# First MLP product kept in four PSUM banks and scaled in place, one plan of taps for all chunks, and an earlier load of silu's table

### What is the reference?

```python
x = x + tanh(g_xattn) * attention(layernorm(x), ctx)          # 16 heads of 64
x = x + tanh(g_ffn)   * mlp(layernorm(x))

def mlp(x, w1, conv_w, conv_b, w2):        # x: 512 tokens x 512, hidden size 2048
    h = bit_linear(x, w1)                  # tokens rounded to 8 bits, weights to -1, 0, 1
    h = depthwise_conv1d(h.T, conv_w, conv_b).T   # 3 taps along the tokens, zero padding
    h = silu(h)
    return bit_linear(h, w2)               # again with a largest magnitude per token
```

### What was edited?

The product of a chunk lands in one of four PSUM banks, and VectorE multiplies it by `up_scale` in place. ScalarE reads that bank twice, for the middle tap with the bias and for the left tap; GpSimd adds the two; VectorE adds the right tap, with the bank as one operand. All 16 chunks go this way, and `hidden` and the three plans are gone. TensorE waits for the right tap of chunk f-4 instead of the scale of chunk f-2. The activation that brings silu's table stands ahead of the third copy of the turned tokens instead of behind the copy of `up_scale`.

```diff
-CONV_PLAN = "GHNHHNNHNNNHNNGH"
-CONV_BUFS, HIDDEN_BUFS = 3, 5
+CONV_BUFS, CHUNK_BANKS = 3, 4
...
-        up_acc, misc, up_spread_acc = banks[:, 4:6], banks[:, 7], banks[:, 3]
+        chunk, misc, up_spread_acc = banks[:, 4:8], banks[:, 7], banks[:, 3]
...
-            pool.memset(hidden[:, :, 0:1], 0.0)
-            pool.memset(hidden[:, :, S + 1:S + 2], 0.0).then_inc(edges_set, 1)
+            pool.memset(left_tap[:, :, 0:1], 0.0).then_inc(edges_set, 1)
...
-            def add_taps(f):
-
-                plan, tile, other = CONV_PLAN[f], conv[:, f % CONV_BUFS], left_tap[:, f % CONV_BUFS]
-                if plan in "GH":
-                    pool.wait_ge(hidden_done, f + 1)
-
-                    wait(pool, act_done, f + 1 - CONV_BUFS)
-                    j = 0 if plan == "G" else 2
-                    ins = pool.tensor_scalar(tile, hidden[:, f % HIDDEN_BUFS, j:j + S], taps[:, f, j:j + 1], conv_bias[:, f:f + 1], ALU.mult, ALU.add)
...
-                pool.wait_ge(products_done, by_plan("NH", f))
-                pool.tensor_tensor(tile, tile, other, ALU.add).then_inc(left_added, 1)
+            def add_left(f):
+
+                pool.wait_ge(products_done, f + 1)
+                tile = conv[:, f % CONV_BUFS]
+                pool.tensor_tensor(tile, tile, left_tap[:, f % CONV_BUFS], ALU.add).then_inc(left_added, 1)
...
             round_w2(range(W2_BEFORE_TILE[3][-1] + 1, W2_LATE))
+            act.activation(silu_warm[:], minus_half[:, 0:1], ACT.Silu)
             copy_xqT(2)
             copy_xqT(3)
             act.wait_ge(up_spread, TC)
             act.copy(up_scale[:], up_spread_acc).then_inc(up_scale_done, 1)
 
-            act.activation(silu_warm[:], minus_half[:, 0:1], ACT.Silu)
-
             def tap_products(f):
-                plan = CONV_PLAN[f]
-                if plan == "G":
-                    return
-                act.wait_ge(hidden_done, f + 1)
-                left = act.activation(left_tap[:, f % CONV_BUFS], hidden[:, f % HIDDEN_BUFS, 0:S], ACT.Copy, scale=taps[:, f, 0:1])
-                if plan == "H":
-                    left.then_inc(products_done, 1)
-                    return
+                act.wait_ge(chunk_scaled, f + 1)
                 wait(act, act_done, f + 1 - CONV_BUFS)
-                act.activation(conv[:, f % CONV_BUFS], hidden[:, f % HIDDEN_BUFS, 1:S + 1], ACT.Identity, bias=conv_bias[:, f:f + 1],
-                               scale=taps[:, f, 1:2]).then_inc(products_done, 1)
+                scaled = chunk[:, f % CHUNK_BANKS]
+                act.activation(conv[:, f % CONV_BUFS], scaled, ACT.Identity, bias=conv_bias[:, f:f + 1], scale=taps[:, f, 1:2])
+                act.activation(left_tap[:, f % CONV_BUFS, 1:S], scaled[:, 0:S - 1], ACT.Copy, scale=taps[:, f, 0:1]).then_inc(products_done, 1)
...
-                if f >= HIDDEN_BUFS:
-                    dve.wait_ge(*conv_ready(f - HIDDEN_BUFS))
-                dve.tensor_tensor(hidden[:, f % HIDDEN_BUFS, 1:S + 1], up_acc[:, f % 2], up_scale[:], ALU.mult).then_inc(hidden_done, 1)
-
-            def add_last_taps(f):
-
-                plan = CONV_PLAN[f]
+                dve.tensor_tensor(chunk[:, f % CHUNK_BANKS], chunk[:, f % CHUNK_BANKS], up_scale[:], ALU.mult).then_inc(chunk_scaled, 1)
+
+            def add_right(f):
+
                 dve.wait_ge(left_added, f + 1)
-                for j in {"N": (2,), "H": (1,), "G": (1, 2)}[plan]:
-                    ins = dve.scalar_tensor_tensor(conv[:, f % CONV_BUFS], hidden[:, f % HIDDEN_BUFS, j:S + j], taps[:, f, j:j + 1], conv[:, f % CONV_BUFS],
-                                                   ALU.mult, ALU.add)
...
+                tile = conv[:, f % CONV_BUFS, 0:S - 1]
+                dve.scalar_tensor_tensor(tile, chunk[:, f % CHUNK_BANKS, 1:S], taps[:, f, 2:3], tile, ALU.mult, ALU.add).then_inc(conv_done, 1)
...
             for f in range(FC):
-                wait(pe, hidden_done, f - 1)
+                wait(pe, conv_done, f + 1 - CHUNK_BANKS)
                 for c in range(DC):
-                    mm = pe.matmul(up_acc[:, f % 2], w1q[:, c, f * P:(f + 1) * P], xqT[:, c], start=(c == 0), stop=(c == DC - 1))
+                    mm = pe.matmul(chunk[:, f % CHUNK_BANKS], w1q[:, c, f * P:(f + 1) * P], xqT[:, c], start=(c == 0), stop=(c == DC - 1))
```

More of the change, by code:

```diff
@@ L235, in gated_cross_attention_block @@
             act_q = sb("act_q", [P, FC, S], BF16, mlp)
-            hidden = sb("hidden", [P, HIDDEN_BUFS, S + 2], F32, mlp)
             conv, left_tap = sb("conv", [P, CONV_BUFS, S], F32, mlp), sb("left_tap", [P, CONV_BUFS, S], F32, mlp)
@@ L261, in gated_cross_attention_block @@
         xq_done, xqT_turned, xqT_done, up_diag, up_spread, up_scale_done = (sem(n) for n in ("xq_done", "xqT_turned", "xqT_done", "up_diag", "up_spread", "up_scale_done"))
-        edges_set, up_done, hidden_done, products_done, left_added, conv_done, act_done = (
-            sem(n) for n in ("edges_set", "up_done", "hidden_done", "products_done", "left_added", "conv_done", "act_done"))
+        edges_set, up_done, chunk_scaled, products_done, left_added, conv_done, act_done = (
+            sem(n) for n in ("edges_set", "up_done", "chunk_scaled", "products_done", "left_added", "conv_done", "act_done"))
         max_turned, down_diag, down_spread = (sem(n) for n in ("max_turned", "down_diag", "down_spread"))
@@ L268, in gated_cross_attention_block @@
         up_gain_done = sem("up_gain_done")
-        right_biased, max_read = sem("right_biased"), sem("max_read")
+        max_read = sem("max_read")
         stored = sem("stored")
@@ L322, in free_pair @@
             wait(eng, scores_done, 2 * (which - 1))
-        def by_plan(plans, f):
-            return sum(CONV_PLAN[g] in plans for g in range(f + 1))
         def conv_ready(f):
@@ L460, in _ @@
             scale_w2(range(W2_BEFORE_TILE[3][-1] + 1, FC))
-            def add_taps(f):
-                plan, tile, other = CONV_PLAN[f], conv[:, f % CONV_BUFS], left_tap[:, f % CONV_BUFS]
-                if plan in "GH":
-                    pool.wait_ge(hidden_done, f + 1)
-                    wait(pool, act_done, f + 1 - CONV_BUFS)
-                    j = 0 if plan == "G" else 2
-                    ins = pool.tensor_scalar(tile, hidden[:, f % HIDDEN_BUFS, j:j + S], taps[:, f, j:j + 1], conv_bias[:, f:f + 1], ALU.mult, ALU.add)
-                    if plan == "G":
-                        ins.then_inc(left_added, 1)
-                        return
-                    ins.then_inc(right_biased, 1)
-                    pool.wait_ge(right_biased, by_plan("H", f))
-                pool.wait_ge(products_done, by_plan("NH", f))
-                pool.tensor_tensor(tile, tile, other, ALU.add).then_inc(left_added, 1)
+            def add_left(f):
+                pool.wait_ge(products_done, f + 1)
+                tile = conv[:, f % CONV_BUFS]
+                pool.tensor_tensor(tile, tile, left_tap[:, f % CONV_BUFS], ALU.add).then_inc(left_added, 1)
+            pool.wait_ge(edges_set, 1)
             for f in range(FC):
-                add_taps(f)
+                add_left(f)
             for f in range(DVE_ROUNDS, FC):
@@ L824, in scale_hidden @@
                     dve.wait_ge(up_scale_done, 1)
-                    dve.wait_ge(edges_set, 1)
-                if f >= HIDDEN_BUFS:
-                    dve.wait_ge(*conv_ready(f - HIDDEN_BUFS))
-                dve.tensor_tensor(hidden[:, f % HIDDEN_BUFS, 1:S + 1], up_acc[:, f % 2], up_scale[:], ALU.mult).then_inc(hidden_done, 1)
-            def add_last_taps(f):
-                plan = CONV_PLAN[f]
-                dve.wait_ge(left_added, f + 1)
-                for j in {"N": (2,), "H": (1,), "G": (1, 2)}[plan]:
-                    ins = dve.scalar_tensor_tensor(conv[:, f % CONV_BUFS], hidden[:, f % HIDDEN_BUFS, j:S + j], taps[:, f, j:j + 1], conv[:, f % CONV_BUFS],
-                                                   ALU.mult, ALU.add)
-                    if plan == "G" and j == 1:
-                        chain.then(ins)
-                ins.then_inc(conv_done, 1)
+                dve.tensor_tensor(chunk[:, f % CHUNK_BANKS], chunk[:, f % CHUNK_BANKS], up_scale[:], ALU.mult).then_inc(chunk_scaled, 1)
+            def add_right(f):
+                dve.wait_ge(left_added, f + 1)
+                tile = conv[:, f % CONV_BUFS, 0:S - 1]
+                dve.scalar_tensor_tensor(tile, chunk[:, f % CHUNK_BANKS, 1:S], taps[:, f, 2:3], tile, ALU.mult, ALU.add).then_inc(conv_done, 1)
             def largest(f):
@@ L851, in _ @@
                 if f >= TAP_LATER:
-                    add_last_taps(f - TAP_LATER)
+                    add_right(f - TAP_LATER)
             for f in range(FC - TAP_LATER, FC):
-                add_last_taps(f)
+                add_right(f)
             for f in range(FC - MAX_LATER, FC):
```

### What does the profiler show before the change?

One profiled execution on the slowest core, in us unless ns is written; L12 is line 12 of the kernel. 1 busy time (PEld: TensorE's weight loads), 2 busy tenths in 40 slices (PEclk: granted clock), 3 DMA queues, 4 the chain that ended last, 5 costly groups with the idle time before them and its releaser, 6 DMA issues.

```text
span 295.4 us, 4147 instructions; the slowest of 8 cores (287.6 to 295.4 us)
## 1 busy us (share of the span) xinstructions
PE 247.9 (84%) x1348; PEld 186.8 (63%) x1348; DVE 209.3 (71%) x357; ACT 188.2 (64%) x378; POOL 163.3 (55%) x189
## 2 busy tenths in 40 slices
PE   8289874999999999999999949968992967745895
PEld 8168564888778778888798727756871334424342
DVE  1682737398986878888879765742767499998854
ACT  1353546285796898988989797642087687861370
POOL 0483234523684645967647379641497399780460
PEclk9759998799999999999999997979998797985599
DMA  6982132713441242654525201000760000000003
GB/s 165 292 273 73 37 105 72 220 70 101 147 142 59 62 166 74 213 171 148 182 73 181 69 17 57 0 0 2 285 285 0 0 3 0 0 0 0 3 0 142
DMA packets 14070, 28.74 MB, mean 97 GB/s; under 512 B 1632, under 2 KB 1760, under 8 KB 13536
## 3 DMA queue, kind: packets, MB, share of 16 engines
q1 hardware_dynamic: 14048, 28.47, 30.1%
HBM read 27.41 MB, written 1.05 MB: 96 GB/s over the span
## 4 chain that ended last, share of the span: by engine, by line
PE 64%; DVE 18%; ACT 6%; issue 5%; POOL 3%; DMA 3%; SPq 0%; DVEq 0%; POOLq 0%; ACTq 0%
PE banks L908 12%; PE banks L901 9%; PE banks L961 8%; PE banks L952 8%; PE banks L980 7%; PE banks L1081 6%; PE banks L972 5%; PE banks L973 5%; DVE conv L835 3%; DVE chunk_max L844 3%; DMA x_sb<-in_x 3%; DVE hidden L828 2%; PE banks L926 2%; DVE probs L700 2%; DVE neg_max L710 2%
## 5 line engine op out<-in xcount | busy, mean ns | idle before, releaser
L419 POOL TENSOR_SCALAR probs<-probs,inv_sum 128x512 f32<-128x512 f32 x64 | 43.6, 694 | 64.1 <-DVE inv_sum L715 63.8
L533 ACT ACTIVATE probs<-banks,neg_max 128x512 f32<-128x512 f32 x64 | 43.7, 692 | 16.0 <-DVE neg_max L710 15.8
L961 PE MATMUL banks<-consts,probs 128*128 128x128 f32 x256 | 35.4, 280 | 11.5 <-DVE ptL L720 8.2
L720 DVE TENSOR_TENSOR ptL<-banks,ptH 128x512 fp32r<-128x512 f32 x64 | 41.1, 683 | 4.5 <-ACT ptH L541 4.3
L710 DVE TENSOR_REDUCE neg_max<-banks 128x2 f32<-128x1024 f32 x32 | 38.9, 1217 | 4.6 <-PE banks L952 4.5
L541 ACT CAST ptH<-banks 128x512 fp32r<-128x512 f32 x64 | 34.5, 592 | 10.8 <-PE banks L961 10.7
L961 PEld LDWEIGHTS banks<-consts,probs 128*128 128x128 f32 x256 | 29.9, 143 | 17.1 <-POOL probs L419 9.7
L972 PE MATMUL banks<-ptH,vHL 128*128 128x512 f32 x64 | 27.7, 433 | 0.8 <-DVE context L728 0.8
L973 PE MATMUL banks<-ptL,vHL 128*128 128x512 f32 x64 | 26.8, 419 | 0.0
L901 PE MATMUL banks<-wVH,acts 128*128 128x256 f32 x128 | 25.4, 297 | 0.6 <-POOL wVL L399 0.3
L1070 PE MATMUL banks<-xqT,w1q 128*128 128x512 bf16 x64 | 18.7, 431 | 7.3 <-DVE hidden L828 7.1
(11 more groups left out here) (125 smaller groups left out, 579.3 us busy)
## 6 DMA issues: line engine op xcount, KB each, us to landing
prep<-in_w SPq DMA_DIRECT2D x48, 256.0 KB, 3.3
act_out<-in_w SPq DMA_DIRECT2D x4, 1024.0 KB, 9.3
stage<-in_wk SPq DMA_DIRECT2D x8, 256.0 KB, 3.0
stage<-in_wq SPq DMA_DIRECT2D x8, 256.0 KB, 4.1
stage<-in_wv SPq DMA_DIRECT2D x8, 256.0 KB, 3.3
stage<-in_wo SPq DMA_DIRECT2D x8, 256.0 KB, 3.2
x_sb<-in_x SPq DMA_DIRECT2D x2, 512.0 KB, 6.7
ct_raw<-in_ctx_t SPq DMA_DIRECT2D x2, 512.0 KB, 9.1
```

The costliest lines, as they stand in the source:

```text
L419: pool.tensor_scalar(tile, tile, inv_sum[:, u % 2, q:q + 1], 1.0, ALU.mult, ALU.mult).then_inc(probs_done, 1)
L533: act.activation(probs[:, u % 2, q], scores[:, u % 2, q], ACT.Exp, bias=neg_max[:, u % 2, q:q + 1], accum_out=row_sum[:, u % 2, q:q + 1]). ...
L720: dve.tensor_tensor(pt_tile(ptL, u, q), turned[:, q], pt_tile(ptH, u, q).bitcast(F32), ALU.subtract).then_inc(pt_low, 1)
L961: mm = pe.transpose(turned[:, q, c], probs[:, u % 2, q, c * P:(c + 1) * P], ident)
```

### What were the times without the change?

| what | before |
|---|---|
| time, median of 3 runs | 297.22 us (296.94 to 298.1) |
| the profiled execution: its time, its span | 297.24 us, 295.4 us (core 5, the slowest) |
| span of the eight cores | 287.6 to 295.4 us |
| busy share of the span | PE 84%, DVE 71%, ACT 64%, POOL 55% |
| 246 to 263 us: busy of 17.00 us | DVE 17.00, POOL 13.86, ACT 13.43, PE 12.35 |
| first scale of a chunk starts, 16th starts (DVE L828) | 232.28 us, 262.60 us |
| last largest magnitude ends, second product starts | 270.94 us, 275.45 us |
| silu's table load (ACT L611) | 230.80 us, for 1.28 us |
| the sum of two taps on POOL (L477) | 14 of them, mean 1448 ns, the shortest 1.27 us |
| copy of a PSUM bank by ACT (L609) | 585 ns |

### Did it help?

Run time went down by 0.92%.

| what | before | after |
|---|---|---|
| time, median of 9 runs | 297.13 us | 294.49 us |
| ratio after / before, 95% interval | | 0.9908 (0.988 to 0.9937) |
| profiled execution: time, span of the slowest core | 297.24, 295.4 us | 294.61, 292.8 us |
| first scale to end of last largest magnitude, median of the 8 cores | 38.74 us (38.51 to 38.84) | 36.55 us (36.47 to 36.77) |
| second product, first to last matmul, the 8 cores | 16.66 to 16.80 us | 15.52 to 16.11 us |

Two of the nine runs after, 306.51 and 308.57 us, had cores 0 and 1 at a granted clock of 0.84 instead of about 0.93, and the ratio leaves them out. The stretch that the change rebuilds is 1.9 to 2.3 us shorter, core by core, and the second product, whose instructions are the same, is 0.6 to 1.3 us shorter.

The account below looks back on a forecast made before the run. ScalarE was to bound the chunk rounds: from 232.97 us, 16 rounds of 1.95 us and the tail end at about 268.8 us, 2.1 us earlier; 1.86 us rounds give 3.6 us. Taking 2.9 us, it predicted 294.3 us, range 291.9 to 296.6 us.

Parts of the forecast that it names:

- VectorE and GpSimd held each other up: Last taps: SBUF collisions explain 1040 ns; with the bank as operand, 18.6 us of taps become 12.0 us.
- ScalarE takes over: Chunk rounds: ScalarE makes 32 tap products instead of 22 and sets the pace at 1.95 us per chunk.
- an allowance for overlap and for the bank: ScalarE's round: products of 719 and 800 ns and a silu near 625 ns, put at 1.95 us.
- the choice of 2.9 us: Whole kernel: gain taken as 2.9 us, given 2.1 us at 1.95 us per chunk and 3.6 us at 1.86.
- the case of 1.95 us per chunk: First scale to last magnitude: ScalarE at 1.95 us per chunk ends it at about 268.8 us, 2.1 us earlier.
- a case of 1.86 us per chunk: Same stretch: ScalarE at 1.86 us, as the closest starts suggest, makes the gain 3.6 us.
- The earlier table load: Before the first scale: brings nothing, hidden by that scale's 4.34 us wait for TensorE.
- Four banks: PSUM banks of the chunks: four suffice, since a bank's tap ends two rounds before its next scale.
- The way to be slower: ScalarE keeps full durations, 2.15 us per chunk: magnitudes end at 271.9 us, kernel 298.2 us; chance of slower 0.08.

### Why was the prediction right, and where its sum was off?

**The main cause.** The kernel gained 2.6 us (297.13 to 294.49 us), and most of it lies in the stretch from the first scale of a chunk to the last largest magnitude, which fell by 2.2 us (38.74 to 36.55 us). The main cause is the scaled chunk's place in a PSUM bank: it ends the collisions of VectorE's last tap with GpSimd's sum (1040 to 749 ns a tap) and shortens ScalarE's two reads. Runs on another chip, where the kernel after with only its table load put back has the stretch of the kernel after, take the gain apart. The one plan alone, with the scaled chunk still in SBUF, brought it to 37.5 us, a gain of 1.2 us. The bank on top of that, with ScalarE's products in their old order (left, then middle), brought it to 33.9 us, a gain of 3.6 us. The new order of ScalarE's products, middle first, then costs 2.6 us, which leaves 36.55 us. The two kernels of the 3.6 us differ in a few more things, the number of banks first of all; but the kernel after with nothing undone but the place took 38.4 us, so the place alone is worth 1.8 us even in the slower order.

**VectorE and GpSimd held each other up: right, and shown.** The prediction read the 1040 ns of the last tap, against 743 ns for the same instruction with an operand in PSUM, as a collision with GpSimd, and expected the bank to end it. After the change the taps take 749 ns, and 16 of them 12.0 us, as forecast. With one plan but SBUF operands they stayed at 1027 ns: a tap that overlapped a sum of GpSimd for 0.45 us took 0.99 us, one that overlapped it for only 0.17 us took 0.74 us. With the bank as operand a tap wholly inside a sum took 0.74 us and the sum its usual 1.27 us. The Trainium skill says in "SBUF — State Buffer", section "Who interferes with whom", that a VectorE instruction with two SBUF inputs contends with a GpSimd instruction that reads SBUF, and that one with at most one SBUF input does not, outside its 2-port modes. The traces agree, with 0.99 and 0.74 us.

**ScalarE takes over: right, by a sum that missed one of its terms.** The prediction had ScalarE set the pace after the change, at 1.95 us per chunk; ScalarE's round is 1.97 us and the chain of waits runs over it. But the 1.95 us were made of instructions that overlap. In fact the middle product waits for the end of the silu directly ahead of it, 0.72 us from start to start, where the kernel before took 0.52 us from the silu to the left product; the other two steps, with the bank as source, are shorter than before, 0.68 and 0.57 us against 0.71 and 0.61. A step that was missed (0.2 us) and an allowance for overlap and for the bank that was too small (0.19 us off records of 2.14 us) nearly cancel, so the closeness of 1.95 to 1.97 us is in part luck. The wait is a price of this change: in the kernel before, the left product stood first. With the left product put first again the step is 0.53 us, ScalarE's round 1.76 us, and the stretch 33.9 us. ScalarE paces that kernel too: VectorE takes 1.85 us a round there, but its last two taps still wait 0.26 and 1.03 us for GpSimd's sums, which wait for ScalarE. So the order of the two products gives back 2.6 us, more than the change gained in the stretch.

**The sum: the step that failed is the choice of 2.9 us.** From the first scale, the case of 1.95 us per chunk gave a stretch of 36.5 us (268.8 less 232.28); the slowest core measured 36.49 us. The prediction then mixed in a case of 1.86 us per chunk, which the wait for the silu excludes in this kernel, and took 2.9 us as the gain where the stretch gave 2.2 us. The other miss is a term that it didn't have: the second product ran 15.52 to 16.11 us instead of 16.66 to 16.80 us, because the granted clock rose from 0.50 to 1.00 sooner, on the slowest core 3.6 us into it instead of 5.6 us. The two misses went opposite ways, so it is by luck that the time came out at 294.49 us, so close to the forecast of 294.3 us. Whether the change causes that earlier rise is not settled: in one profile of the kernel with one plan alone, on cores of one die, the clock rose 3.0 us into the product on one core and 6.0 us on another, and the product took 15.47 and 16.94 us.

**The earlier table load: right that it gains nothing.** It was forecast to bring nothing, as the first scale waits for TensorE meanwhile. With the load put back behind the copy of `up_scale`, the stretch was 36.47 to 36.62 us, and ScalarE still waited 0.72 us for the first scaled chunk. The early place even costs a little: on four of the eight cores of the kernel after the first scale waits 4.45 to 4.71 us for TensorE, against 4.29 to 4.35 us with the late load.

**Four banks: enough, with less room than said.** The right tap that reads a bank was to end two rounds before the next scale in that bank. In the kernel after one such tap ends at 246.69 us, TensorE starts the next product in that bank at 246.75 us, finishes it in 1.04 us, and the scale starts at 248.57 us: about one round, with 0.8 us to spare.

**The way to be slower did not come about.** It had ScalarE take the full 2.15 us of its records per chunk. The starts lie closer than that: the two products, recorded with 0.78 and 0.68 us, are followed after 0.68 and 0.57 us. Reading the bank instead of SBUF helped there too: the two products took 778 and 680 ns, against 818 and 707 ns when the scaled chunk was put back into SBUF. The Trainium skill, in "VectorE: DVE Perf Modes", section "The TRN2 errata — SBUF-src ops pay a fixed extra latency per instruction", gives ScalarE 172 cycles of fixed cost from PSUM and 224 from SBUF. At the 1.2 GHz of that table the difference is an estimate of 43 ns; the traces show 40 and 27 ns.

### What carries over to other kernels?

When VectorE and GpSimd work in one stretch, look for VectorE instructions with two SBUF operands and ask whether one operand can stay in PSUM: here that took the taps from 1040 to 749 ns. When work moves to another engine, write out that engine's order with its waits, not only its durations: a wait for the instruction just ahead of it cost about 0.2 us a round (1.97 against 1.76 us), and exchanging two independent instructions more than doubled the gain of the stretch (33.9 against 36.55 us, from 38.74 us). In a forecast, keep a stage's sum apart from what the clock does in the next one.

### What did the runs show of the hardware that was not expected?

Of two instructions that collided over SBUF here, the one that started second was lengthened. With one plan and SBUF operands a tap that started 0.83 us after a sum took 0.99 us, and one that started with it 1.82 us, over twice the free 0.74 us; a sum that started 0.07 us behind a tap took 1.81 us instead of 1.27, and the tap 0.75 us. The long collisions come early: of the first six taps four took 1.16 to 1.82 us, while later ones settled to 0.74 and 0.99 us in turn.

And the rise of TensorE's clock in the second product came at anything from 2.7 to 6.0 us after its start, over the cores and kernels here on which the 4.5 us ahead of the product passed alike.
